# Two cross-attention layers on eight cores: the second layer's key and value projections moved from the kernel's start to late in layer 0

## The chip, the cores and the metric

The kernel runs on the 8 cores of one Trainium2 chip. Each core computes one of 8 batch elements, with no exchange between cores. The metric is the device time of one execution in microseconds (us), that of the slowest core.

## The reference, cut to what matters

Per batch element x is 100x512 and the context 361x512, all float32. Both layers read the same context.

```python
def layer0(x, ctx):                       # 16 heads of 32
    a = layer_norm(ctx, gamma, beta)
    Q, K, V = heads(x @ Wq.T), heads(a @ Wk.T), heads(a @ Wv.T)
    p = softmax(where(mask, Q @ K.T * 32**-0.5, -inf))
    return x + tanh(gate) * (merge(p @ V) @ Wo.T)

def layer1(x, ctx):                       # 32 query heads of 16, 8 key/value heads
    q, k, v = x @ Wq + bq, ctx @ Wk + bk, ctx @ Wv + bv
    p = softmax(q @ k.T * 16**-0.5 + mask)
    y = merge(p @ v) @ Wo + bo + x
    return layer_norm(y) * gamma + beta
```

Layer 1's keys and values come from the raw context, so they depend on nothing that layer 0 computes.

## The kernel before, in words

Everything is written out by hand: one program for each engine, ordered by semaphores. The context comes twice: by tokens (`ctx_tok`, 3 tiles of 121 tokens, 256 KB each with their padding, one transfer each: `ctx0` to `ctx2`) for layer 0's normalisation, and turned (`ctxT`, 512 features over partitions, 728 KB) for layer 1's projections.

**SP** (L301 to L354) issues all loads on one queue, in the order of the list at L317: `ctxT`, `wk1` and `wv1` (728, 256 and 256 KB), the three token tiles, `cols` (constants, 151 KB), `mask0` (35 KB), `xT` (200 KB), `wq0_first` (half of layer 0's query weights, 512 KB), `wk0_first` (a quarter of the key weights, 256 KB), `wq0_rest` (512 KB), `wk0_rest` (768 KB), `wv0_first` and `wv0_rest` (512 KB each), then `wo0`, `wq1`, `mask1`. Then SP waits for `k1_hi` and `k1_lo` and stacks layer 1's keys through DRAM (`stack`, L308: two writes to `k_park`, three reads to `k1_stack`), loads `rows` and `wo1`, waits for all of `v0`, and so on.

**TensorE** (L357 to L683) is the engine whose order is written out most finely. It runs 14 warm-up matmuls on zeros (L435), layer 1's keys (`k1`, L440, 4 matmuls of 128x362, 8 passes in the trace), then `values1(0)`, the turning of context tiles 0 and 1 (`turn_context`, L451), `values1(1)`, tile 2, `values1(2)` (4 matmuls of 128x128, 8 passes, for each tile). Then `queries0((0, 1))` (L371), `keys0(0)` (L380), `queries0((2, 3))`, `scores0(0)` (L484), `keys0(1)`, and from there a hand-made interleaving (L531 to L568) of key projections, turns of the probabilities (`turns`, L422), value projections `values0` (three-pass float32r matmuls, L364), scores and products. `scores0(3)` stands at L551, the last third of `values0(2)` at L557, `values_by_probs0(0)` at L559. Layer 1's scores begin at L605 and need `k1_stack`.

**VectorE**: statistics of each context tile (L814, 816), the normalisation of all three only after all statistics (L821), the split of `aT` in high and low parts (L825), then the six additions that put layer 1's values with their bias into `v1` (L831 to L841), then `keys0(0)` copied out, and maxima and copies per head group. **ScalarE**: `k1` out of its bank (L735), `aT` out of four banks (L738), `q0` (L741), the high part of `wk0` (L744), then of the first half of `wv0` (L746), and only then the first exponentials (L756); the second half of `wv0` follows at L757. **GpSimd**: reciprocal roots, mask, low parts of `wv0` (L975), `k1_hi` and `k1_lo` (L980, L982), then the expanded reciprocals (L988).

Of the kernel before, what the change touches and what calls it, by code (L numbers as in the profile page):

```python
# [21 lines left out]
P = 128  # L22
# [114 lines left out]
def layers_kernel(nc, ctx_d, cols_d, xT_d, wq0_d, wk0_d, mask0_d, wv0_d, ctxT_d, wk1_d, wv1_d, rows_d, wo0_d, wq1_d,  # L137
                  mask1_d, wo1_d, out_d):
    ctx = ExitStack()
    with ctx:  # L140
# [13 lines left out]
        CTX_BANKS = [banks[0], banks[1], banks[2], banks[6]]  # L154
        V1_BANK = TURN[1]
        Q0_BANK, Q1_BANKS = TURN[0], [*TURN, OUT, FILL_A]
# [145 lines left out]
        def _(sp):  # L302
            half = slice(0, NC // 2), slice(NC // 2, NC)

            def load(name, dst, src):
                sp.dma_start(dst, src).then_inc(loaded[name], 16)  # L306
# [10 lines left out]
            for name, dst, src in (  # L317
                    ("ctxT", ctxT[:, :, :], ctxT_d), ("wk1", wk1[:, :, :], wk1_d), ("wv1", wv1[:, :, :], wv1_d),
                    *((f"ctx{t}", ctx_tok[:, t, :], ctx_d[:, t, :]) for t in range(KT)), 
                    ("cols", cols[:, :], cols_d), ("mask0", mask_u8[0:TQ, :], mask0_d), ("xT", xT[:, :, :], xT_d),  # L320
                    ("wq0_first", wq0[:, half[0], :], wq0_d[:, half[0], :]),
                    ("wk0_first", wk0[:, 0, :, :], wk0_d[:, 0, :, :]),
                    ("wq0_rest", wq0[:, half[1], :], wq0_d[:, half[1], :]),
                    ("wk0_rest", wk0[:, 1:NC, :, :], wk0_d[:, 1:NC, :, :]),
                    ("wv0_first", wv0[:, half[0], :], wv0_d[:, half[0], :]),
                    ("wv0_rest", wv0[:, half[1], :], wv0_d[:, half[1], :])):
                load(name, dst, src)

            load("wo0", wo0[:, :, :], wo0_d)
            load("wq1", wq1[:, :, :], wq1_d)  # L330
            load("mask1", mask1[:, :, :], mask1_d)
            sp.wait_ge(stack_zero, 1)
            sp.wait_ge(k1_hi_ready, 1)
            sp.wait_ge(k1_lo_ready, 1)
            stack([k1_hi[:, :], k1_lo[:, :]], k_park, k_parked, k1_stack[:, :, :], DH1, (0, 1, 0), k1_stacked)
            load("rows", rows[:, :], rows_d)
            load("wo1", wo1[:, :, :], wo1_d)
            sp.wait_ge(v0_ready, KT)
# [18 lines left out]
        def _(pe):  # L357
# [31 lines left out]
            def values0(t, part=(0, 1)):  # L389
                ins = three_pass(V0_BANKS[t][0:KP, :], lambda i: [a[:, i, t * KP:(t + 1) * KP] for a in (aT_hi, aT_lo)],  # L390
                                 lambda i: (wv0_hi[:, i, :], wv0_lo[:, i, :]), NC, part)
                if part[0] == part[1] - 1:
                    ins.then_inc(v0_done, 1)

            def turn(n, job):
# [16 lines left out]
                if n < 2:  # L412
                    pe.wait_ge(v1_ready, 1)
                    pe.wait_ge(q0_ready, 2)
# [22 lines left out]

            pe.wait_ge(loaded["ctxT"], 16)
            pe.wait_ge(loaded["wk1"], 16)
            for c in range(NC):  # L440
                ins = nc.tensor.matmul(FILL_B[:, 0:KN], wk1[:, c, :], ctxT[:, c, 0:KN], start=(c == 0), stop=(c == NC - 1))
            ins.then_inc(k1_done, 1)
            pe.wait_ge(loaded["wv1"], 16)

            def values1(t):
                for c in range(NC):
                    ins = nc.tensor.matmul(V1_BANK[0:KP, t * P:(t + 1) * P], ctxT[:, c, t * KP:(t + 1) * KP], wv1[:, c, :],  # L447
                                           start=(c == 0), stop=(c == NC - 1))
                return ins

            def turn_context(t):  # L451
                pe.wait_ge(normed, t + 1)
                for c in range(NC):
                    ins = nc.tensor.transpose(CTX_BANKS[c][:, t * KP:(t + 1) * KP], ctx_tok[0:KP, t, c * P:(c + 1) * P],  # L454
                                              ident[0:KP, 0:KP])
                    if t == KT - 1:
                        ins.then_inc(ctx_turned, 1)


            values1(0)  # L460
            pe.wait_ge(loaded["cols"], 16)
            turn_context(0)
            turn_context(1)
            values1(1)
            turn_context(2)
            values1(2).then_inc(v1_done, 1)
            pe.wait_ge(loaded["xT"], 16)
# [52 lines left out]
            def turns(*jobs):  # L520
                for job in jobs:
                    turn(TURN_OF[job], job)
# [5 lines left out]
            scores0(0)  # L528
            pe.wait_ge(k1_ready, 1)
            pe.wait_ge(loaded["wk0_rest"], 16)  # L530
# [18 lines left out]
            values0(1, (2, 3))  # L549
            turns(("head", 10), ("head", 11))  # L550
            scores0(3)  # L551
            scale(1)
            pe.wait_ge(v0_ready, 2)
            values0(2, (0, 3))
            values0(2, (1, 3))
            turns(("head", 12), ("head", 13))
            values0(2, (2, 3))  # L557
            turns(("head", 14), ("head", 15))
            values_by_probs0(0)  # L559
            values_by_probs0(1)  # L560
# [125 lines left out]
        def _(act):  # L686
# [46 lines left out]
            act.wait_ge(nbk_ready, 1)  # L733
            act.wait_ge(k1_done, 1)
            copy(k1[:, :], FILL_B[:, 0:KN], scale=-DH1 ** -0.5, bias=nbk1[:, :]).then_inc(k1_ready, 1)  # L735
            for c in range(NC):
# [28 lines left out]
            values0(1)  # L765
            evacuations(("head", 11), ("scale0", 1))
            exps(3)
# [14 lines left out]
        def _(dve):  # L782
# [47 lines left out]

            dve.wait_ge(loaded["cols"], 16)  # L831
            dve.wait_ge(v1_done, 1)
            dve.wait_ge(v1_zero, 1)
            for t in range(KT):
                for e in range(2):
                    def half(ap):
                        return ap.rearrange("p (j e d) -> p j e d", e=2, d=DH1)[:, :, e, :]
                    ins = nc.vector.tensor_tensor(
                        v1[0:KP, t, :, e * DH1:(e + 1) * DH1].rearrange("p (j e) d -> p j e d", e=2)[:, :, e, :],
                        half(V1_BANK[0:KP, t * P:(t + 1) * P]), half(cols[0:KP, COLS["bv1"]]), ALU.add)  # L840
            ins.then_inc(v1_ready, 1)  # L841
            keys0(0)
# [32 lines left out]
            dve.wait_ge(turned, TURN_OF["scale0", 1] + 1)  # L875
            expand0(nc.vector, NC - 1).then_inc(expanded0_last, 1)
            evacuate_head(14)
            page0(0)
# [73 lines left out]
        def _(pool):  # L952
# [22 lines left out]
            for half in range(2):  # L975
                cs = slice(2 * half, 2 * half + 2)
                pool.wait_ge(wv0_hi_ready, half + 1)
                minus(nc.gpsimd, wv0_lo[:, cs, :], wv0[:, cs, :], wv0_hi[:, cs, :]).then_inc(wv0_lo_ready, 1)
            pool.wait_ge(k1_ready, 1)
            times(k1_hi[:, :], k1[:, :], 1.0).then_inc(k1_hi_ready, 1)  # L980
            pool.wait_ge(k1_hi_ready, 1)
            minus(nc.gpsimd, k1_lo[:, :], k1[:, :], k1_hi[:, :]).then_inc(k1_lo_ready, 1)  # L982

            for g in range(NC - 1):
                pool.wait_ge(inverted0, g + 1)
                if g >= 2:
                    pool.wait_ge(turned, TURN_OF["scale0", g - 2] + 1)
                expand0(nc.gpsimd, g).then_inc(expanded0, 1)  # L988
# [114 lines left out]
```

## Time and profile before

| | us |
|---|---|
| median of 3 runs | 97.2 (97.07 to 97.67) |
| the profiled execution's own time | 97.38 |
| its span on the slowest core (core 2), first to last instruction | 95.4 |
| spans of all 8 cores | 92.8 to 95.4 |
| PE busy on core 2 | 82.7 (87% of the span) |

The profile is one execution, read on each core. "PE" is TensorE's matmul, "PEld" its weight load, DVE VectorE, ACT ScalarE, POOL GpSimd, SP SyncE, whose DMA issues are marked SPq. PEclk is the granted TensorE clock as a share of 2.4 GHz, so 0.50 is 1.2 GHz. Between the 95.4 us of the span and the 97.38 us of the execution lie 1.98 us outside of all instructions.

### The profile page before, as it was taken

What the parts mean: (1) busy time and instruction counts of PE and PEld (TensorE: products, weight loads), DVE (VectorE), ACT (ScalarE), POOL (GpSimd) and SP (SyncE); (2) the same over time, 40 slices, a digit from 0 to 9 for tenths busy, and PEclk for the clock granted to TensorE, in tenths of its full rate; (3) what the DMA queues carried; (4) which work ended last, traced back from release to release, by engine and by line L of the source; (5) the groups of instructions that cost most, each with busy time, mean ns of one, the idle gap of its engine ahead of it and who ended that gap; (6) DMA issues with size and microseconds to landing.
All of it is one profiled execution on the core that took longest, in us unless ns stands there. A gap on an engine that the chain in (4) does not pass through costs nothing.

```text
span 95.4 us, 2063 instructions; the slowest of 8 cores (92.8 to 95.4 us)
## 1 busy us (share of the span) xinstructions
PE 82.7 (87%) x751; PEld 68.2 (71%) x751; DVE 50.3 (53%) x165; ACT 45.0 (47%) x133; POOL 21.1 (22%) x38
## 2 busy tenths in 40 slices
PE   3975919999899999999999989999999999998600
PEld 3963619987559797686886889988798887766100
DVE  0000692593096592383853132479996887953370
ACT  5000030800589382496871102279999898921000
POOL 7600165000045970102950003110000210000020
PEclk9999996699999999999999999999999999999996
DMA  1898998999999604069997500042200000000003
GB/s 15 263 199 249 308 278 136 270 417 234 258 313 341 260 7 156 0 106 134 259 388 102 148 0 0 0 171 80 57 0 0 7 0 0 0 7 0 0 0 86
DMA packets 4292, 12.51 MB, mean 131 GB/s; under 512 B 616, under 2 KB 1960, under 8 KB 3852
## 3 DMA queue, kind: packets, MB, share of 16 engines
q1 hardware_dynamic: 4284, 12.39, 47.6%
q8 instruction: 6, 0.10, 0.5%
q14 instruction: 2, 0.02, 0.0%
HBM read 10.87 MB, written 0.99 MB: 124 GB/s over the span
## 4 chain that ended last, share of the span: by engine, by line
PE 65%; issue 12%; DMA 9%; DVE 6%; ACT 2%; SPq 1%; POOLq 1%; POOL 0%; DVEq 0%; ACTq 0%
PE bank L364 15%; PE bank L422 10%; DMA ctx_tok<-in_ctx 9%; PE bank L380 5%; PE bank L605 4%; PE bank L576 4%; PE bank L371 4%; PE bank L515 4%; PE bank L484 3%; PE bank L447 3%; PE bank L498 3%; PE bank L642 2%; DVE stats L816 2%; PE bank L454 2%; SPq L306 1%
## 5 line engine op out<-in xcount | busy, mean ns | idle before, releaser
L704 ACT ACTIVATE probs<-bank,nmax 128x361 f32<-128x361 f32 (+1 forms) x41 | 22.9, 569 | 3.0 <-DVE nmax L786 2.8
L786 DVE CUSTOM_DVE_ANT_0 bank<-bank,mask 128x361 f32<-128x361 f32 (+1 forms) x41 | 21.2, 549 | 5.0 <-PE bank L605 2.0
L422 PEld LDWEIGHTS bank<-cols,probs 128*121 128x121 f32 (+1 forms) x123 | 17.6, 184 | 2.1 <-issue 1.3
L422 PE MATMUL bank<-cols,probs 128*121 128x128 f32 (+1 forms) x123 | 18.7, 271 | 0.0
L282 DVE COPY probsT<-bank 121x384 f32<-121x384 f32 (+1 forms) x18 | 9.3, 514 | 6.1 <-PE bank L422 6.0
L688 ACT ACTIVATE probsT<-bank 121x384 f32<-121x384 f32 (+1 forms) x23 | 10.8, 471 | 1.9 <-PE bank L422 1.8
L605 PE MATMUL bank<-k_stack,q_stack 96*128 96x362 f32 x21 | 9.1, 435 | 0.2
L704 ACT ACTIVATION_READ_ACCUMULATOR probs<-bank,nmax 128x1 f32 (+1 forms) x41 | 8.6, 210 | 0.0
L816 DVE BATCH_NORM_STATS2 stats<-ctx_tok 121x6 f32<-121x512 f32 x3 | 2.1, 687 | 10.3 <-DMA ctx_tok<-in_ctx 10.3
L265 POOL TENSOR_TENSOR wv_lo<-wv,wv_hi 128x1024 fp32r<-128x1024 f32 x2 | 4.7, 2360 | 12.4 <-ACT wv_hi L688 12.4
L956 POOL TENSOR_TENSOR rstd<-moments,nhalf 121x1 f32<-121x1 f32 (+1 forms) x4 | 2.5, 637 | 17.8 <-DVE moments L811 17.8
L436 PE MATMUL bank<-v 128*128 128x128 f32 x28 | 4.9, 355 | 1.5 <-POOL v L962 1.5
L642 PE MATMUL bank<-probsT,v 121*32 121x128 f32 x144 | 5.8, 276 | 0.0
L436 PEld LDWEIGHTS bank<-v 128*128 128x128 f32 x28 | 4.7, 267 | 1.5 <-POOL v L962 1.5
L786 DVE DVE_READ_ACCUMULATOR2_ANT nmax<- 128x1 f32 (+1 forms) x41 | 5.7, 140 | 0.0
L605 PEld LDWEIGHTS bank<-k_stack,q_stack 96*128 96x128 f32 x21 | 3.9, 187 | 2.0 <-ACT probs L704 1.2
L380 PE MATMUL bank<-aT,wk 128*128 128x362 f32 x16 | 5.3, 476 | 0.0
L731 ACT ACTIVATE tgate<-cols 128x1 f32<-128x1 f32 x1 | 0.2, 203 | 10.3 <-DMA cols<-in_cols 10.3
L364 PE MATMUL bank<-wv_hi,aT_hi 128*121 128x512 f32 x12 | 5.0, 415 | 0.0
L364 PE MATMUL bank<-wv_hi,aT_lo 128*121 128x512 f32 x12 | 4.9, 407 | 0.0
L688 ACT ACTIVATE scaleT<-bank 128x100 f32<-128x100 f32 (+2 forms) x7 | 1.9, 269 | 6.1 <-PE bank L425 4.3
L642 PEld LDWEIGHTS bank<-probsT,v 121*32 121x32 f32 x144 | 4.2, 109 | 0.9 <-issue 0.2
(108 smaller groups left out, 143.8 us busy)
## 6 DMA issues: line engine op xcount, KB each, us to landing
wo<-in_wo SPq DMA_DIRECT2D x2, 1024.0 KB, 14.9
wq<-in_wq SPq DMA_DIRECT2D x2, 512.0 KB, 10.3
wv<-in_wv SPq DMA_DIRECT2D x2, 512.0 KB, 14.6
wq<-in_wq SPq DMA_DIRECT2D x1, 1024.0 KB, 21.4
ctx_tok<-in_ctx SPq DMA_DIRECT2D x3, 256.0 KB, 8.3
wk<-in_wk SPq DMA_DIRECT2D x1, 768.0 KB, 12.8
ctxT<-in_ctxT SPq DMA_DIRECT2D x1, 728.0 KB, 6.7
mask<-in_mask SPq DMA_DIRECT2D x1, 722.0 KB, 23.4
```

Of the source, the lines that this page charges most:

```text
L265: return eng.tensor_tensor(out, whole, hi.bitcast(F32), ALU.subtract)
L282: copy(out, turn_bank(n)[0:KP, 0:KT * width].rearrange("p (t q) -> p t q", t=KT)).then_inc(out_of_turn[name], 1)
L364: ins = nc.tensor.matmul(out, l, r, start=(i == 0), stop=(i == n - 1))
L380: ins = nc.tensor.matmul(K0_BANKS[c][:, 0:KN], wk0[:, c, i, :], aT[:, i, 0:KN], start=(i == 0), stop=(i == NC - 1))
L422: ins = nc.tensor.transpose(turn_bank(n)[0:KP, t * width:(t + 1) * width], probs[0:width, i % NPROBS, t * KP:(t + 1) * KP], ident[0:width, ...
L436: nc.tensor.matmul(FILL_A[:, 0:P], zeros[:, 0:P], zeros[:, 0:P], start=True, stop=True)
L605: ins = nc.tensor.matmul(bank, q1_stack[:, kv, :, :].rearrange("r g q -> r (g q)")[:, place], k1_stack[:, kv, :], start=True, stop=True)
L642: ins = nc.tensor.matmul(OUT[32 * j:32 * (j + 1), i * P:(i + 1) * P], v1[0:KP, t, kv, :], probs_t, start=False, stop=(e == 1 and t == KT - 1),
L688: return nc.scalar.activation(out, in_, ACT.Identity, **affine)
L704: nc.scalar.activation(probs[0:rows_n, u % NPROBS, 0:TK], bank[0:rows_n, 0:TK], ACT.Exp, bias=nmax[0:rows_n, u:u + 1], scale=-1.0, accum_o ...
L786: nc.vector.tensor_tensor_reduce(out=bank[0:rows_n, 0:TK], in0=bank[0:rows_n, 0:TK], in1=mask, scale=scale, scalar=F32_MAX, op0=ALU.add, o ...
L816: nc.vector.bn_stats(stats[0:KP, t, :], ctx_tok[0:KP, t, :]).then_inc(stats_ready, 1)
```

## The change: what it does

The load list starts with the token tiles, `cols`, `xT` and `wq0_first`; `mask0` comes after `wq0_rest`; `ctxT`, `wk1`, `wv1` come after `wv0_rest`. `rows` and `wo1` are issued ahead of the wait for `k1_hi`. On TensorE `keys1()` runs between `turns(10, 11)` and `scores0(3)`, `values1()` between `turns(12, 13)` and the last third of `values0(2)`. Both write the bank `OUT`. The six additions of `v1` on VectorE, the copy of `k1` on ScalarE and `k1_hi`, `k1_lo` on GpSimd move to match. The 14 warm-up matmuls stay as they are.

```diff
-        V1_BANK = TURN[1]
+        K1_BANK, V1_BANK = OUT, OUT
...
             for name, dst, src in (
-                    ("ctxT", ctxT[:, :, :], ctxT_d), ("wk1", wk1[:, :, :], wk1_d), ("wv1", wv1[:, :, :], wv1_d),
                     *((f"ctx{t}", ctx_tok[:, t, :], ctx_d[:, t, :]) for t in range(KT)), 
-                    ("cols", cols[:, :], cols_d), ("mask0", mask_u8[0:TQ, :], mask0_d), ("xT", xT[:, :, :], xT_d),
+                    ("cols", cols[:, :], cols_d), ("xT", xT[:, :, :], xT_d),
                     ("wq0_first", wq0[:, half[0], :], wq0_d[:, half[0], :]),
                     ("wk0_first", wk0[:, 0, :, :], wk0_d[:, 0, :, :]),
                     ("wq0_rest", wq0[:, half[1], :], wq0_d[:, half[1], :]),
-                    ("wk0_rest", wk0[:, 1:NC, :, :], wk0_d[:, 1:NC, :, :]),
+                    ("mask0", mask_u8[0:TQ, :], mask0_d), ("wk0_rest", wk0[:, 1:NC, :, :], wk0_d[:, 1:NC, :, :]),
                     ("wv0_first", wv0[:, half[0], :], wv0_d[:, half[0], :]),
-                    ("wv0_rest", wv0[:, half[1], :], wv0_d[:, half[1], :])):
+                    ("wv0_rest", wv0[:, half[1], :], wv0_d[:, half[1], :]),
+                    ("ctxT", ctxT[:, :, :], ctxT_d), ("wk1", wk1[:, :, :], wk1_d), ("wv1", wv1[:, :, :], wv1_d)):
                 load(name, dst, src)
...
             load("mask1", mask1[:, :, :], mask1_d)
+            load("rows", rows[:, :], rows_d)
+            load("wo1", wo1[:, :, :], wo1_d)
             sp.wait_ge(stack_zero, 1)
             sp.wait_ge(k1_hi_ready, 1)
             sp.wait_ge(k1_lo_ready, 1)
             stack([k1_hi[:, :], k1_lo[:, :]], k_park, k_parked, k1_stack[:, :, :], DH1, (0, 1, 0), k1_stacked)
-            load("rows", rows[:, :], rows_d)
-            load("wo1", wo1[:, :, :], wo1_d)
...
                 if n < 2:
-                    pe.wait_ge(v1_ready, 1)
                     pe.wait_ge(q0_ready, 2)
...
+            def keys1():
+                pe.wait_ge(v0_ready, 1)
+                pe.wait_ge(loaded["ctxT"], 16)
+                pe.wait_ge(loaded["wk1"], 16)
+                for c in range(NC):
+                    ins = nc.tensor.matmul(K1_BANK[:, 0:KN], wk1[:, c, :], ctxT[:, c, 0:KN], start=(c == 0), stop=(c == NC - 1))
+                ins.then_inc(k1_done, 1)
+
+            def values1():
+                pe.wait_ge(k1_ready, 1)
+                pe.wait_ge(loaded["wv1"], 16)
+                for t in range(KT):
+                    for c in range(NC):
+                        ins = nc.tensor.matmul(V1_BANK[0:KP, t * P:(t + 1) * P], ctxT[:, c, t * KP:(t + 1) * KP], wv1[:, c, :],
+                                               start=(c == 0), stop=(c == NC - 1))
+                ins.then_inc(v1_done, 1)
...
-            values1(0)
             pe.wait_ge(loaded["cols"], 16)
-            turn_context(0)
-            turn_context(1)
-            values1(1)
-            turn_context(2)
-            values1(2).then_inc(v1_done, 1)
+            for t in range(KT):
+                turn_context(t)
...
             turns(("head", 10), ("head", 11))
+            keys1()
             scores0(3)
             scale(1)
...
             turns(("head", 12), ("head", 13))
+            values1()
             values0(2, (2, 3))
             turns(("head", 14), ("head", 15))
+            pe.wait_ge(v1_ready, 1)
             values_by_probs0(0)
...
-            evacuations(("head", 11), ("scale0", 1))
+            evacuate(TURN_OF["head", 11], ("head", 11))
+            act.wait_ge(k1_done, 1)
+            copy(k1[:, :], K1_BANK[:, 0:KN], scale=-DH1 ** -0.5, bias=nbk1[:, :]).then_inc(k1_ready, 1)
+            evacuate(TURN_OF["scale0", 1], ("scale0", 1))
...
             expand0(nc.vector, NC - 1).then_inc(expanded0_last, 1)
+            dve.wait_ge(v1_done, 1)
+            dve.wait_ge(v1_zero, 1)
...
             for g in range(NC - 1):
+                if g == 2:
+                    pool.wait_ge(k1_ready, 1)
+                    times(k1_hi[:, :], k1[:, :], 1.0).then_inc(k1_hi_ready, 1)
+                    pool.wait_ge(k1_hi_ready, 1)
+                    minus(nc.gpsimd, k1_lo[:, :], k1[:, :], k1_hi[:, :]).then_inc(k1_lo_ready, 1)
```

## Rows read from the trace of the kernel before

**Rows 1.** The page: busy tenths in 40 slices of the span, 2.385 us each.

```profile
PE   3975919999899999999999989999999999998600
```

**Rows 2.** Spans of the cores: us, mean granted clock.

```profile
core 2: 95.4 us, clock 0.972
...
core 5: 94.7 us, clock 0.986
core 6: 94.3 us, clock 0.992
```

**Rows 3.** Chain that ended last, core 2: start us, us, engine, line.

```profile
2.13 8.18 DMA ctx_tok<-in_ctx
...
15.06 1.67 PE bank L447 x8
...
18.89 1.76 PE bank L371 x16
...
26.18 2.63 PE bank L380 x8
...
43.83 0.62 PE bank L422 x6
44.45 0.80 PE bank L484 x8
```

**Rows 4.** Chains of core 6 and, last line, core 5.

```profile
15.14 0.88 PE bank L447 x8
...
17.30 1.76 PE bank L371 x16
...
17.88 1.76 PE bank L371 x16
```

**Rows 5.** Landing, core 6: wq loads (wq0_first shortest), wk loads (wk0_rest longest).

```profile
DMA to landing us min/median/max: 10.8/11.3/19.9
...
DMA to landing us min/median/max: 7.6/10.7/13.8
```

**Rows 6.** Window, core 6: us, busy, then PEclk, DMA share, GB/s.

```profile
2.00:9.00 7.00, 5.79 (x29) 5.62 (x28) 0.00 (x0) 0.02 (x1) 2.00 (x1) 1.00 0.89 226
```

**Rows 7.** Windows, core 2.

```profile
18.00:22.00 4.00, 4.00 (x27) 3.47 (x27) 3.72 (x14) 1.26 (x3) 0.00 (x0) 0.95 1.01 409
```

**Rows 8.** Timeline, core 6: issue of wq0_first, ScalarE's wait for wv0_first, PE's next step.

```profile
6.04 0.73 SPq L306 DMA_DIRECT2D wq<-in_wq  x1
...
25.78 1.06 ACT L688 ACTIVATE wv_hi<-wv 128x1024 fp32r<-128x1024 f32 x1 [0.85 <-DMA wv<-in_wv]
...
27.48 1.05 PE L422 MATMUL bank<-cols,probs 100*121 100x100 f32 x6 [0.26 <-issue]
```

**Rows 9.** First turns with PE's idle time before them, cores 5 and 7; core 7's clock.

```profile
14.70 1.02 PE L454 MATMUL bank<-cols,ctx_tok 121*128 121x121 f32 x8 [3.07 <-DVE ctx_tok L823]
...
13.82 1.35 PE L454 MATMUL bank<-cols,ctx_tok 121*128 121x121 f32 x8 [2.75 <-DVE ctx_tok L823]
...
15.00:16.00 1.00, 1.00 (x6) 1.00 (x6) 0.00 (x0) 0.00 (x0) 0.92 (x2) 0.50 1.01 410
```

**Rows 10.** Timeline, core 2: warm-up, third tile, v1 additions, k1, stacked scores.

```profile
1.53 4.91 PE L436 MATMUL bank<-v 128*128 128x128 f32 x28 [1.53 <-POOL v L962]
...
12.36 0.68 DVE L816 BATCH_NORM_STATS2 stats<-ctx_tok 121x6 f32<-121x512 f32 x1
...
13.36 1.61 DVE L823 TENSOR_SCALAR ctx_tok<-ctx_tok,moments,rstd 121x512 f32<-121x512 f32 x3
...
20.98 0.87 DVE L838 TENSOR_TENSOR v<-bank,cols 121x64 f32<-121x64 f32 x6
...
34.21 0.97 POOL L265 TENSOR_TENSOR k_lo<-k,k_hi 128x362 fp32r<-128x362 f32 x1
...
48.21 0.18 DVE L796 RECIPROCAL rinv<-den 100x4 f32<-100x4 f32 x1
...
64.42 0.40 PE L605 MATMUL bank<-k_stack,q_stack 96*128 96x362 f32 x1
```

**Rows 11.** The page's DMA issues: count, KB each, us to landing.

```profile
k_stack<-k_park SPq DMA_DIRECT2D x3, 181.0 KB, 5.9
```

More of the change, by code:

```diff
@@ L436, in _ @@
                 nc.tensor.matmul(FILL_A[:, 0:P], zeros[:, 0:P], zeros[:, 0:P], start=True, stop=True)
[L438 to L445, printed above, removed]
-                for c in range(NC):
-                    ins = nc.tensor.matmul(V1_BANK[0:KP, t * P:(t + 1) * P], ctxT[:, c, t * KP:(t + 1) * KP], wv1[:, c, :],
-                                           start=(c == 0), stop=(c == NC - 1))
-                return ins
+            def keys1():
+                pe.wait_ge(v0_ready, 1)
+                pe.wait_ge(loaded["ctxT"], 16)
+                pe.wait_ge(loaded["wk1"], 16)
+                for c in range(NC):
+                    ins = nc.tensor.matmul(K1_BANK[:, 0:KN], wk1[:, c, :], ctxT[:, c, 0:KN], start=(c == 0), stop=(c == NC - 1))
[8 more added lines that the diff above has]
+                ins.then_inc(v1_done, 1)
             def turn_context(t):
@@ L528, in _ @@
             scores0(0)
-            pe.wait_ge(k1_ready, 1)
             pe.wait_ge(loaded["wk0_rest"], 16)
@@ L733, in _ @@
             act.wait_ge(nbk_ready, 1)
-            act.wait_ge(k1_done, 1)
-            copy(k1[:, :], FILL_B[:, 0:KN], scale=-DH1 ** -0.5, bias=nbk1[:, :]).then_inc(k1_ready, 1)
             for c in range(NC):
@@ L829, in _ @@
                 minus(nc.vector, aT_lo[:, c, 0:KPAD], aT[:, c, 0:KPAD], aT_hi[:, c, 0:KPAD]).then_inc(aT_lo_ready, 1)
[L831 to L841, printed above, removed]
             keys0(0)
@@ L876, in _, with half @@
             expand0(nc.vector, NC - 1).then_inc(expanded0_last, 1)
+            dve.wait_ge(v1_done, 1)
+            dve.wait_ge(v1_zero, 1)
+            for t in range(KT):
+                for e in range(2):
+                    def half(ap):
+                        return ap.rearrange("p (j e d) -> p j e d", e=2, d=DH1)[:, :, e, :]
+                    ins = nc.vector.tensor_tensor(
+                        v1[0:KP, t, :, e * DH1:(e + 1) * DH1].rearrange("p (j e) d -> p j e d", e=2)[:, :, e, :],
+                        half(V1_BANK[0:KP, t * P:(t + 1) * P]), half(cols[0:KP, COLS["bv1"]]), ALU.add)
+            ins.then_inc(v1_ready, 1)
             evacuate_head(14)
@@ L978, in _ @@
                 minus(nc.gpsimd, wv0_lo[:, cs, :], wv0[:, cs, :], wv0_hi[:, cs, :]).then_inc(wv0_lo_ready, 1)
[L979 to L982, printed above, removed]
             for g in range(NC - 1):
+                if g == 2:
[3 more added lines that the diff above has]
+                    minus(nc.gpsimd, k1_lo[:, :], k1[:, :], k1_hi[:, :]).then_inc(k1_lo_ready, 1)
                 pool.wait_ge(inverted0, g + 1)
```

## The prediction

> **What bounds the kernel now.** I read the page's slices first, then the spans of the cores, the chain that ended last, and windows and timelines of the cores that differ. The slices show two parts [rows 1]. In the first six slices (up to 14 us) PE has holes, with the DMA engines 0.89 busy in that time [rows 6]; from the seventh on PE is at eights and nines until the tail. So from the first queries to the middle of layer 1 every pass added to PE costs its own length, and every microsecond by which that block starts earlier is won. The reader is to see that the start is set by loads and the rest by PE.
>
> The chain of core 2 says how the start comes about [rows 3]: the first token tile lands at 2.13 + 8.18 = 10.31 us, and `queries0` begins at 18.89. From there each piece follows the last: `keys0(1)` at 26.18, the turns of heads 10 and 11 at 43.83, `scores0(3)` at 44.45. The span minus the start of `queries0` is 95.4 - 18.9 = 76.5 us on core 2 and 94.3 - 17.3 = 77.0 us on core 6 [rows 2 to 4]. I therefore work with the start of `queries0` on each core plus some 77 us; the slowest core is the time.
>
> **What is removed ahead of the start.** The three loads moved behind `wv0_rest` are 728 + 256 + 256 = 1240 KB, or 1.27 MB. Between 2 and 9 us, when they are moved, core 6 gets 226 GB/s [rows 6]: 1.27 / 0.226 = 5.6 us, and I take 5.7 for the shift of every load from `ctx0` to `wv0_rest`. The ends are 3.1 us, the price at the fastest rate seen (rival B), and 7 us, if the whole of that window goes with them. `mask0` moves by 35 KB, at most 0.2 us: nothing, as its 1.3 us of GpSimd work has some 4 us before the first maxima.
>
> On PE the early passes go too: 8 for the keys and 24 for the values. On core 6 one piece of `values1` beside the turns is 0.88 us at full clock, on core 2 it is 1.67 at the lower one [rows 3, 4]. They filled time in which PE waited for tiles or for `wq0_first`, except the last two on core 2.
>
> **What then sets the start, core by core.** Two conditions remain for `queries0`. (a) The turned context: statistics of the third tile, its normalisation and its turning. On core 2 that is 12.36 to 14.97 on DVE [rows 10], 2.6 us, and I add 0.5 for the last transposes. (b) `wq0_first`. On core 6 it is issued at 6.04 and lands 10.8 later, at 16.84 [rows 5, 8], against a start of 17.30 [rows 4]: 0.46 us of slack. After: 16.84 - 5.7 = 11.15. The turns, which ended before 17.30 - 0.88 = 16.4 there, end before 16.4 - 5.7 = 10.7, so (b) decides, and the gain at this point is 17.30 - 11.15 = 6.15 us.
>
> The next load that core 6 feels is `wv0_first`: ScalarE waits 0.85 us for it ahead of the first exponentials, and PE 0.26 us behind that [rows 8]. It moves by 5.7 while the start moves by 6.15, so ScalarE is 1.3 late instead of 0.85, and PE waits 0.7 instead of 0.26. Gain on core 6: 6.15 - 0.44 = 5.7 us. For core 5, whose start at 17.88 [rows 4] has some 0.7 us of slack over its `wq0_first`, it gives 6.3 us. On core 2 the start was late because of the tiles and the lower clock, not of `wq0_first`: with (a) as its bound, the third tile's statistics at 12.36 - 5.7 = 6.7 and 3.1 us on top give 9.8, a gain of 9 us, and it stops being the slowest. `wk0_rest` is issued 2 us after `wq0_first` and takes 13.8 instead of 10.8 [rows 5], so it lands 5 us behind it, and `keys0(1)` comes 7.3 us after the start [rows 3]: covered, with some 2 us left; without that cover it costs its lateness.
>
> **What is added.** `keys1`: 8 passes of 362 columns, as `keys0(1)`, which takes 2.63 us [rows 3] (2.46 where the passes follow without a switch): 2.55. `values1`: three pieces as the 0.88 us of core 6 [rows 4]: 2.65. Sum 5.2 us (ends 5.1 and 5.4), and nothing hides it: in this stretch PE stands at nines [rows 1] and the chain goes from piece to piece with no gap between 43.83 and 44.45 and `scores0(3)` [rows 3].
>
> The waits that come with it, and what is queued behind them:
> - `keys1` waits for `v0_ready` 1, which is there 5 us before PE comes, and for loads that by 5.5 MB of bytes land before 30 us. Nothing.
> - ScalarE waits for `k1_done` with the evacuation of scale 1 and exps(3) behind it. Those need scores that PE makes after `keys1` anyhow. The copy of 0.56 us fits under scores0(3) (0.80) [rows 3]. Nothing; if the cover were gone, up to 0.6 us.
> - DVE puts six additions, 0.87 us [rows 10], between `expand0` and head 14. DVE reaches its reciprocals at 48.21, under 4 us after scores0(3) began at 44.45 [rows 3, 10], while `values1` ends about 6 us after it. PE then has a third of `values0(2)` and two turns (0.62 [rows 3]) before it asks for `v1_ready`. The third is about 1 us by my estimate, so nothing; with the turns alone the wait would be 0.4 us.
> - GpSimd: `k1_hi`, `k1_lo` (the longer 0.97 us [rows 10]) now stand ahead of the third expansion, needed only 4 to 5 us later. Nothing.
> - SP: `rows` and `wo1` are moved past the wait and cost 0.9 us of issue at a time when SP is idle. The `k1` chain begins later: `keys1` at about 38.7 on core 2's scale shifted by 5.7, `k1_lo` about 5 us later, the parks at most as long as the stacks' 5.9 [rows 11], the stacks, and 1.3 of issue: near 57 us. The first user, the stacked scores at 64.42 [rows 10], moves to about 64: some 7 us of cover. `q1_zero` behind it on the queue waits for the last `v0`, near 49, and is issued when the stacks are.
>
> **Sum.** Core 6: 94.3 - 5.7 + 5.2 = 93.8. Core 5: 94.7 - 6.3 + 5.2 = 93.6. Core 2: 95.4 - 9 + 5.2 = 91.6. The slowest is near 93.8, or 1.6 us under the 95.4 of before; with the 1.98 us outside, 95.8 us against the profiled execution's 97.38. That execution lies 0.18 us over the median, so I put the median of the changed kernel at 95.6 us.
>
> **Rivals.**
> (A) The lower clock. Core 7 is idle for 2.75 us before the turns and then runs at 0.50; core 5 is idle for 3.07 us and its same turns take 1.02 us, not 1.35 [rows 9]. On core 2 `values1` beside the turns took 1.67 instead of 0.88 us [rows 3, 4], at the 1.2 GHz level for some 3.3 us. So idle time of this length brings the lower level on some cores. After the change the second hole closes, but PE has a hole between the warm-up, which ends at 6.44 [rows 10], and the first turns near 8, and one of about 1.5 us between the turns and `wq0_first`. Speaking against: no core dropped at the first hole of 1 to 2 us. If it comes on a core bound by loads, it costs 3.3 / 2 = 1.65 us, less the ScalarE wait of 0.7 that it hides: 96.6 to 97.2 us, say 97.0. The Trainium skill (TensorE: Matmul & The Clock Gate, "What's actually happening") has the lower level as the default and activity as what releases it. By that rule the emptier start is a risk; the traces show both outcomes.
>
> (B) Slower than before: the moved loads weren't worth 5.7 us. Place: the DMA queue ahead of `wq0_first`. Core 2 gets 409 GB/s between 18 and 22 us [rows 7]. If the three loads would have passed at that rate, the shift is 1.27 / 0.409 = 3.1 us, core 6 ends at 94.3 - 3.1 + 5.2 = 96.4 and the kernel at 98.2 us. It decides from a shift below 4.1 us, where core 6 comes to 95.4. Against it: the engines' share in 2 to 9 us is already 0.89 at only 226 GB/s [rows 6]. The Trainium skill (HBM Reference, "Specifications (TRN2)") gives some 358 GB/s for each core of a pair; by that figure the estimate of the shift would be 3.5 us and the result slower, near 97.8 us. The rows of this stretch are well under it.
>
> (C) The loads come sooner still. The token tiles no longer share the queue with `ctxT`, and if the holes in the flow go, the shift is about 7 us: core 6 ends at 92.5, the kernel at 94.3 us.
>
> **How the numbers follow.** Forecast 95.6 us with chance 0.50; A 0.22; B 0.08; C 0.20. The range goes from just under C to past A: 94.0 to 97.3 us, leaving out B and half of the extremes. About 1% (1.0 us) is what a measurement of this kernel can tell from no change. Faster by over 1% (under 96.2): nearly all of the forecast's 0.50, all of C, a small part of A: 0.72. Within 1% (96.2 to 98.2): most of A and a rest of the others: 0.17. Slower: B and an A that hits two stretches: 0.11.
>
> **What would show each step.** The first token tile lands near 4.5 us, `queries0` starts at 9.5 to 11.5 us on all cores and waits for the `wq` load on several. ScalarE waits near 1 us for `wv` ahead of the first exponentials. L364 between the turns starts 5 to 6 us earlier on the slow cores, and `values_by_probs0(0)` less than 1 us earlier. The moved matmuls are 2.5 and 2.65 us long with no PE wait on `k1_ready` or `v1_ready`. The granted clock is 1.00 from 5 to 20 us. It is wrong if `queries0` starts after 12.5 us, if the clock falls on the slowest core, or if PE waits for `v1_ready`.

## The result, and the profile after

Over 22 runs each the changed kernel takes 98.65 us (97.45 to 99.77), the kernel before 97.05 us (96.53 to 98.17). The ratio is 1.0149, with a 95% interval of 1.012 to 1.0179: slower by 1.5%, where 95.6 us was forecast and nothing over 97.3. The profiled execution took 98.64 us with a span of 96.2. Of the 98.64, 2.44 us lie outside of the span, against 1.98 before. Ratios leave out executions in which one half of the cores is over 1% behind the other at a lower clock or which are over 1.5% above the fastest (10 of these 22), so the medians of all 22 lie further apart than the ratio says.

First the page of the changed kernel (slowest core, core 2): busy tenths of PE and granted clock in 40 slices of 2.405 us.

```profile
PE   3997199989999999999999999999999999998600
...
PEclk9999855799999999999999999999999999999985
```

PE is at eights and nines from the sixth slice on, where before it was so from the seventh [rows 1]: the start did come earlier. But the fifth to eighth slice of the clock read 8, 5, 5, 7. The spans show which cores that hits (us, mean granted clock):

```profile
core 0: 93.4 us, clock 0.995
core 1: 93.7 us, clock 0.995
core 2: 96.2 us, clock 0.948
core 3: 96.2 us, clock 0.949
...
core 6: 96.2 us, clock 0.939
```

Three cores with a mean clock near 0.94 end at 96.2; the other five end at 93.4 to 94.4. Before, the slowest was at 95.4 with 0.972 [rows 2]. The chain that ended last on core 2 (start us, us, what) tells where the time lies:

```profile
3.08 8.83 DMA wq<-in_wq
12.04 3.71 PE bank L371 x16
15.75 3.63 PE bank L380 x8
19.38 1.78 PE bank L371 x16
...
40.72 2.46 PE bank L442 x8
43.17 0.80 PE bank L482 x8
...
46.72 2.64 PE bank L450 x24
49.36 0.94 PE bank L364 x4
50.30 0.62 PE bank L421 x6
50.91 1.17 PE bank L496 x48
```

`queries0((0, 1))` begins at 12.04 instead of 18.89 [rows 3], 6.85 us earlier. Its 16 passes then take 3.71 us where the same passes for the other pair take 1.78, and `keys0(0)` takes 3.63 us where the moved `keys1` (L442), as many passes of as many columns, takes 2.46. The last three lines show that no wait stands between `values1` (L450) and the products at L496. Now the timeline of core 2 (start us, us, instructions; in brackets the idle time before them and what ended it):

```profile
3.82 0.69 DVE L817 BATCH_NORM_STATS2 stats<-ctx_tok 121x6 f32<-121x512 f32 x1 [3.82 <-DMA ctx_tok<-in_ctx]
...
8.36 1.62 PE L457 MATMUL bank<-cols,ctx_tok 121*128 121x121 f32 x12 [0.49 <-DVE ctx_tok L824]
...
12.04 3.71 PE L371 MATMUL bank<-xT,wq 128*128 128x100 f32 x16 [2.07 <-DMA wq<-in_wq]
```

and its windows (us, then PE, PEld, DVE, ACT, POOL busy, granted clock, DMA share, GB/s):

```profile
8.00:10.00 2.00, 1.62 (x12) 1.23 (x12) 1.22 (x3) 0.53 (x3) 0.71 (x1) 1.00 1.03 191
10.00:12.00 2.00, 0.00 (x0) 0.00 (x0) 1.48 (x4) 2.00 (x4) 0.00 (x0) 0.79 0.96 370
12.00:14.00 2.00, 1.96 (x9) 1.99 (x10) 1.79 (x5) 0.06 (x1) 0.01 (x1) 0.50 1.19 398
...
16.00:18.00 2.00, 2.00 (x4) 1.01 (x3) 0.00 (x0) 0.00 (x0) 0.00 (x0) 0.50 1.00 259
18.00:20.00 2.00, 2.00 (x13) 1.54 (x11) 0.54 (x1) 0.00 (x0) 0.00 (x0) 1.00 0.94 337
```

The turns end at 9.98 and PE is empty for 2.07 us until `wq0_first` lands. In that hole the clock falls to 0.50 (1.2 GHz), and it stays there from 12 to 18 us though PE is busy all the time: the first 6 us of real work behind the hole run at half speed. The price is 3.71 - 2.00 for the queries (2.00 on core 0, below) and 3.63 - 2.46 for the keys, 2.9 us. On core 0 the same place looks like this:

```profile
11.67 2.00 PE L371 MATMUL bank<-xT,wq 128*128 128x100 f32 x16 [1.65 <-DMA wq<-in_wq]
...
19.94 1.06 ACT L688 ACTIVATE wv_hi<-wv 128x1024 fp32r<-128x1024 f32 x1 [0.42 <-DMA wv<-in_wv]
```

A hole of 1.65 us, no fall before the tail (the last 2 to 6 us, in which the clock is at 0.50 on every core of every profile), and an end at 93.4. On core 6 the order is another one:

```profile
8.86 2.32 PE L457 MATMUL bank<-cols,ctx_tok 121*128 121x121 f32 x12 [1.91 <-DVE ctx_tok L824]
12.06 3.71 PE L371 MATMUL bank<-xT,wq 128*128 128x100 f32 x16 [0.88 <-DMA wq<-in_wq]
```

Its clock is at 0.50 from about 9.2 us, just behind the first hole (the 1.91 us between warm-up and turns), and stays there until 16.1, so the queries are hit just as on core 2. Core 4 falls late in its first hole (2.35 us), but is at 0.50 only from 8.9 to 12.3 and ends at 94.0: there the slow passes fill time in which PE would have waited for `wq0_first`. So cores 2 and 3 fall in the second hole, cores 4 and 6 at the first.

### The profile page after: what moved, and what is told of

It is laid out like the page before. It is cut to its first block, busy times and chain, and to the rows that moved or that the text cites. A ratio compares the mean times of both kernels' runs of the same rounds, so it can differ in the third digit from the quotient of the medians.

```text
span 96.2 us, 2063 instructions; the slowest of 8 cores (93.4 to 96.2 us)
## 1 busy us (share of the span) xinstructions
PE 85.2 (89%) x751; PEld 69.8 (73%) x751; DVE 51.6 (54%) x165; ACT 45.1 (47%) x133; POOL 21.0 (22%) x38
## 4 chain that ended last, share of the span: by engine, by line
PE 67%; issue 12%; DMA 9%; DVE 2%; ACT 2%; SPq 2%; POOLq 1%; POOL 0%; DVEq 0%; ACTq 0%
PE bank L364 15%; PE bank L421 10%; DMA wq<-in_wq 9%; PE bank L380 7%; PE bank L371 6%; PE bank L605 4%; PE bank L576 4%; PE bank L513 4%; PE bank L482 3%; PE bank L450 3%; PE bank L496 3%; PE bank L442 3%; PE bank L642 2%; SPq L306 2%; ACT probs L704 1%
## 5 line engine op out<-in xcount | busy, mean ns | idle before, releaser
L435 PE MATMUL bank<-v 128*128 128x128 f32 x28 | 6.3, 427 | 1.5 <-POOL v L962 1.5
L371 PE MATMUL bank<-xT,wq 128*128 128x100 f32 x32 | 5.6, 350 | 2.1 <-DMA wq<-in_wq 2.1
L371 PEld LDWEIGHTS bank<-xT,wq 128*128 128x128 f32 x32 | 5.4, 261 | 2.5 <-issue 2.3
L435 PEld LDWEIGHTS bank<-v 128*128 128x128 f32 x28 | 6.0, 332 | 1.5 <-POOL v L962 1.5
L380 PE MATMUL bank<-aT,wk 128*128 128x362 f32 x16 | 6.5, 560 | 0.0
L793 DVE COPY kT<-bank 128x362 f32<-128x362 f32 x4 | 2.1, 534 | 7.4 <-PE bank L380 5.6
L380 PEld LDWEIGHTS bank<-aT,wk 128*128 128x128 f32 x16 | 3.6, 235 | 2.5 <-issue 1.6
```

The lines of the kernel that those rows point to most:

```text
L371: ins = nc.tensor.matmul(Q0_BANK[:, o * TQ:(o + 1) * TQ], wq0[:, c, o * P:(o + 1) * P], xT[:, c, :], start=(c == 0 and o == 0), stop=(c == ...
L380: ins = nc.tensor.matmul(K0_BANKS[c][:, 0:KN], wk0[:, c, i, :], aT[:, i, 0:KN], start=(i == 0), stop=(i == NC - 1))
L435: nc.tensor.matmul(FILL_A[:, 0:P], zeros[:, 0:P], zeros[:, 0:P], start=True, stop=True)
```

## The experiments

Two theories stood. **Clock**: the loads and the moved passes cost about what was forecast, and idle PE before the start lets the clock fall; filling the holes with work brings the time down. **Load order**: the moved loads bring less than the 5.1 us that the passes cost, whatever the clock does.

**1. Both holes filled.** Warm-up 20 matmuls instead of 14, and 8 matmuls on zeros between the turns and the wait for `wq0_first`. The function `fill(n)` issues n of the same zero matmuls as the warm-up.

```diff
-WARM_UP = 14
+WARM_UP = 20
...
             for t in range(KT):
                 turn_context(t)
+            fill(8)
             pe.wait_ge(loaded["xT"], 16)
```

> Changed kernel plus matmuls on zeros in TensorE's two idle stretches: warm-up 14 to 20, and 8 more between the last context turn and the wait for wq0_first. Theory T1 (the result is slower because on some cores TensorE idles near 7 and 10 to 12 us, falls to 1.2 GHz and stays there for up to 6.6 us, 3.3 us lost on the slowest core): granted clock 1.00 from 9 to 20 us on all or nearly all cores, queries0 still starts near 12 us, time 95.7 to 96.4 us, 2 to 3 us under the changed kernel. Rival T2 (the loads moved less than 5.7 us and that alone is the loss): the clock may be cured but the time stays above 97.5 us. Rival T3 (the moved projections cost more than their passes, through contention or waits): above 97.5 us as well, with the loss after 40 us.

96.37 us (96.00 to 97.47, 4 runs), ratio to before 0.9897 (0.9843 to 0.9951). No core falls to 0.50 before the tail, and the slowest ends at 94.7. The timeline of its core 2 has the zero matmuls at L439 and the same first queries:

```profile
9.63 1.96 PE L439 MATMUL bank<-v 128*128 128x128 f32 x16
11.92 2.00 PE L371 MATMUL bank<-xT,wq 128*128 128x100 f32 x16 [0.34 <-DMA wq<-in_wq]
```

2.00 us in place of 3.71, after a hole of 0.34 us. The clock theory holds for the bulk of the loss. But 96.4 is still 0.8 over the forecast, so it isn't all. The filler has a price of its own in this: in the mean of the cores `wq0_first` lands at 11.7 us and `queries0` starts 0.35 us later, as the zero matmuls are not always done.

**2. The same fill on the kernel before**, 10 matmuls between `values1(0)` and the first turn.

```diff
             values1(0)
+            fill(10)
             pe.wait_ge(loaded["cols"], 16)
```

> Kernel before plus 10 matmuls on zeros between values1(0) and the first context turn, where it idles 1.6 to 3.1 us. T1: the fall to 1.2 GHz on some of its cores near 12 to 15 us goes, worth up to 1.65 us on those cores: 96.0 us or 1.0 under before; if the loads set the slowest core instead, no difference (96.7 to 97.2). T2 and T3 say nothing of it; they expect 97.0.

Three of five executions had cores held near 0.81 (106.88 to 108.7 us), one had a single core 3 us behind the rest (99.61), and the last took 96.98 us: inconclusive, and repeated as experiment 12.

**3. A quarter of the moved work**, to price the passes alone. `keys1` and `values1` compute only chunk 0 of four; 24 of their 32 passes are left out, so layer 1's keys and values are partial sums.

```diff
-                for c in range(NC):
+                for c in range(1):
...
-                    for c in range(NC):
+                    for c in range(1):
```

> As e1_fill, but keys1 and values1 compute only the first of their four feature chunks, so three quarters of layer 1's key and value projections are left out (24 of 32 passes). If the added work costs just its passes on TensorE, 5.1 us in all (2.46 + 2.64), this is 0.75 x 5.1 = 3.8 us faster than e1_fill. T3: more than 4.5 us faster. If something else (the k1 chain, ScalarE) hid part of it: under 3.2 us.

93.16 us (92.75 to 93.76), ratio 0.9584 (0.950 to 0.9668); 3.2 us under experiment 1 in the medians and 3.9 in the profiled spans (94.7 to 90.8). Three quarters of 5.1 is 3.8, and the two readings lie on either side or near it: the moved passes cost about their own length, and little or nothing of it is hidden. Counted on each core from the start of `queries0` to the end, the mean is 82.1 us in experiment 1 and 78.1 here, 4.0 us.

**4. The load order of before**, the whole list with `mask0`, and else as in experiment 1 (warm-up 44, so that PE stays busy).

```diff
-WARM_UP = 20
+WARM_UP = 44
...
+                    ("ctxT", ctxT[:, :, :], ctxT_d), ("wk1", wk1[:, :, :], wk1_d), ("wv1", wv1[:, :, :], wv1_d),
                     *((f"ctx{t}", ctx_tok[:, t, :], ctx_d[:, t, :]) for t in range(KT)), 
...
-                    ("wv0_rest", wv0[:, half[1], :], wv0_d[:, half[1], :]),
-                    ("ctxT", ctxT[:, :, :], ctxT_d), ("wk1", wk1[:, :, :], wk1_d), ("wv1", wv1[:, :, :], wv1_d)):
+                    ("wv0_rest", wv0[:, half[1], :], wv0_d[:, half[1], :])):
```

> As e1_fill (with 44 warm-up matmuls, to keep TensorE busy to about 14 us) but with the load order of the kernel before: ctxT, wk1 and wv1 first. It measures what the load order is worth with the clock kept: the start of queries0 goes from near 12 back to 16.5 to 17.2 us. If the shift is 4.8 us (read from the landing of wq0_first, 16.6 to 11.8), the time is 4.5 to 5 us above e1_fill. At my forecast of 5.7 us, 5.5 or more above it. T2: 3.5 us or less above it.

100.82 us (100.50 to 101.43), ratio 1.0387 (1.0305 to 1.0468), which is 4.45 us over experiment 1. `queries0` starts at 15.98 to 17.44 against 11.77 to 12.36, 4.7 us later in the mean of the cores. The chain of its core 6:

```profile
1.53 12.29 PE bank L435 x88
13.82 1.24 PE bank L461 x12
15.06 1.79 PE bank L439 x16
16.86 1.76 PE bank L371 x16
```

Here the zero matmuls themselves set the start: they end at 16.86, and `wq0_first`, issued at 5.07 us and the shortest of the three `wq` loads, had landed at 15.57.

```profile
DMA to landing us min/median/max: 10.5/10.9/19.6
```

No core of this run waits for the load. So the landings say more than the starts: in the mean of the cores `wq0_first` lands at 16.1 us here and at 11.7 in experiment 1. The load order is worth about 4.4 us by this, and its price is 5.1 us of passes. So the other theory holds too, for a smaller part: the moved loads bring less than the passes cost.

**5 and 6. Which hole.** Only the second hole filled (warm-up 14, fill 8), then only the first (warm-up 20, no fill).

```diff
-WARM_UP = 20
+WARM_UP = 14
```

> Changed kernel plus only the 8 matmuls on zeros between the last context turn and the wait for wq0_first (warm-up 14 as before). If the idle stretch from 10 to 12 us is the one that costs the clock, this equals e1_fill (about 96.4 us, 1.0 us under before). If the stretch between the warm-up and the first turns does it, it stays near the changed kernel (98.5 us). If both add up, between: 97 to 98 us, with the fall near 9 us on some cores and near 11 to 12 us on none.

```diff
-            fill(8)
```

> Changed kernel plus only a warm-up of 20 instead of 14 matmuls. If the stretch from 10 to 12 us is what costs the clock: no change against the changed kernel, 98 to 98.7 us, with granted clock 0.50 from about 11.5 us on some cores. If the first stretch does it: near 96.4 us.

With the second alone filled: 97.52 us (95.89 to 101.25, 10 runs), ratio 0.9951 (0.9876 to 1.0025); the ratio rests on only four of them, so the median says more. In its profile two cores fall, at the first hole; core 3 ends last. Its timeline and one window:

```profile
9.64 2.65 PE L461 MATMUL bank<-cols,ctx_tok 121*128 121x121 f32 x12 [2.62 <-DVE ctx_tok L829]
12.09 2.31 PE L439 MATMUL bank<-v 128*128 128x128 f32 x16
14.23 1.93 PE L371 MATMUL bank<-xT,wq 128*128 128x100 f32 x16
```

```profile
10.00:12.00 2.00, 2.00 (x12) 2.00 (x11) 0.55 (x1) 0.21 (x1) 0.00 (x0) 0.50 0.81 307
```

The turns take 2.65 us instead of 1.4 to 1.6, and the filler behind them now delays the queries to 14.23: a filler sized for full clock becomes a cost when the clock has already gone. With the first alone filled: 97.51 to 105.64 us, median 99.17 of 4 runs, too few for a ratio. The profile has four cores at 0.50 from about 11.5 to 18 us and one for a shorter time. Its core 2:

```profile
12.18 3.71 PE L371 MATMUL bank<-xT,wq 128*128 128x100 f32 x16 [2.42 <-DMA wq<-in_wq]
```

The four end at 96.2 to 97.1, the cores that keep their clock at 93.1 to 94.0. So both holes can drop the clock. Left open, the second cost more here, since it lies straight ahead of the real work; core 6 of the changed kernel shows that a fall at the first can cost as much when it lasts. It takes both fills.

**7. ScalarE's wait for `wv0_first`.** As experiment 1, with the first exponentials ahead of the copies of `wv0`.

```diff
             key_weights_hi(3)
-            value_weights_hi(0)
...
             exps(0)
+            value_weights_hi(0)
+            evacuate(TURN_OF["head", 1], ("head", 1))
             value_weights_hi(1)
-            evacuations(("head", 1), ("head", 3))
+            evacuate(TURN_OF["head", 3], ("head", 3))
```

> e1_fill with ScalarE's order changed: the first four exponentials ahead of the high half of wv0, so that they no longer wait for wv0_first. If that wait (0.3 to 1.5 us on ScalarE, up to 0.9 us on TensorE) holds the slowest core of e1_fill, 0.4 to 0.9 us faster than e1_fill and TensorE without a wait at the first turns. If it was hidden: no difference.

96.94 us (96.16 to 97.17), ratio 0.9899 (0.9786 to 1.0012): nothing over experiment 1. The chain of core 7, the slowest at 95.3:

```profile
4.00 12.82 DMA wq<-in_wq
16.86 2.04 PE bank L371 x16
...
24.17 0.95 ACT wv_hi L693
25.19 4.74 POOL wv_lo L265 x2
30.07 3.01 PE bank L364 x12
```

The wait moved rather than went: GpSimd makes the low parts of both halves at once (4.74 us) and `values0` waits for them at 30.07. (The load at the head of this chain, issued at 4.00 us, is `wq0_rest`: `queries0((0, 1))` had begun at 12.09, and `queries0((2, 3))` waited 0.39 us for its weights. So on one core the second `wq` load took over as the bound for a moment.)

**8 and 9. Keys ahead of queries**, to start on `wk0_first` (256 KB) before `wq0_first` (512 KB) is there; 9 differs from 8 only in leaving ScalarE's order as in the changed kernel.

```diff
-                    ("cols", cols[:, :], cols_d), ("xT", xT[:, :, :], xT_d),
-                    ("wq0_first", wq0[:, half[0], :], wq0_d[:, half[0], :]),
+                    ("cols", cols[:, :], cols_d),
                     ("wk0_first", wk0[:, 0, :, :], wk0_d[:, 0, :, :]),
+                    ("xT", xT[:, :, :], xT_d),
+                    ("wq0_first", wq0[:, half[0], :], wq0_d[:, half[0], :]),
...
-            fill(8)
+            fill(3)
...
+            pe.wait_ge(loaded["wk0_first"], 16)
+            keys0(0)
             pe.wait_ge(loaded["xT"], 16)
             pe.wait_ge(loaded["wq0_first"], 16)
             queries0((0, 1))
-            pe.wait_ge(loaded["wk0_first"], 16)
-            keys0(0)
```

> e7_exps_first with the first key projection (keys0(0)) ahead of the queries and its weights ahead of xT and wq0_first in the queue; 3 instead of 8 fillers. TensorE then does useful work from about 10.6 us instead of waiting for wq0_first until about 12: if the wait for wq0_first is what bounds the start, 1.0 to 1.4 us faster than e7, about 94.7 us. If a later load (wk0_rest, wv0_rest) takes over as the bound: less than 0.5 us.

> keys0(0) and its weights ahead of the queries, as in e8, but ScalarE's order as in the changed kernel and e1_fill; warm-up 20, 3 fillers. TensorE starts useful work near 10.6 instead of 12 us. If the start is the bound: 1.0 to 1.4 us under the e1_fill kernel of this call. If wv0_first (landing near 20.5 us) is the bound once the start is earlier: ScalarE's wait for it grows from 0.3 to 1.5 us to 1.5 to 2.8 us and the gain is under 0.3 us.

Kernel 8 took 105.0 to 105.6 us in all 6 executions, kernel 9 took 104.65 to 105.11 in 7 of 8 and 95.74 in one. The spans of the profiled execution of kernel 9:

```profile
core 0: 102.2 us, clock 0.836
...
core 4: 92.7 us, clock 0.991
```

and two windows of its core 1:

```profile
10.00:14.00 4.00, 4.00 (x24) 3.00 (x22) 3.15 (x8) 2.29 (x4) 0.00 (x0) 1.00 1.02 337
...
18.00:22.00 4.00, 4.00 (x17) 2.16 (x18) 3.28 (x10) 3.23 (x9) 0.96 (x1) 0.81 1.02 393
```

Cores that keep their clock end near 92.6, about 1 us under those of experiment 11. But 13 of 14 executions took 104.65 us or more; in the two that were profiled, six and four cores go to 0.81 at about 15 us and stay there up to the tail. What the order is worth at full clock rests on one execution, and as a kernel it is no candidate.

**10 to 12. The three that matter, again, on one chip**: the changed kernel, experiment 1, experiment 2, 12 runs each (no edit but an unused constant).

> The changed kernel with nothing changed but a constant that no code reads, to have it beside the others on one chip. T1 (clock): in each execution at least one core has a granted clock under 0.965 in the mean and a span over 95.5 us, while cores with 0.985 and more end at 91 to 94 us; time 98.0 to 98.7 us.

> e1_fill again beside the changed kernel. T1: 96.0 to 96.8 us, 1.5 to 2.5 us under the changed kernel, no core's mean clock under 0.975. A rival in which the first result was the chip's state: within 0.5 us of the changed kernel.

> e2_before_fill again (kernel before plus 10 matmuls on zeros ahead of the first context turn). T1: the kernel before also pays for the clock on some cores (mean clock 0.96 to 0.975, spans over 95); with the fillers 96.0 to 96.6 us, 0.5 to 1 us under before. If its slowest cores are set by loads, no difference.

| kernel | us, median of 12 (range) | ratio to before, 95% interval |
|---|---|---|
| 10: changed | 98.25 (97.34 to 98.81) | 1.0133 (1.009 to 1.0177) |
| 11: changed, both holes filled | 96.42 (95.64 to 96.72, and two at 108.8) | 0.9929 (0.9891 to 0.9966) |
| 12: before, hole filled | 98.63 (97.29 to 99.06, and five at 105.8 to 108.6) | 1.0088 (1.0044 to 1.0131) |

Ten and eleven repeat the first reading: 1.8 us for idle time filled with zeros. In the profile of 10 the clock falls early on five of eight cores, in that of 11 on none. Core 1 of kernel 10, granted clock in 40 slices:

```profile
PEclk9999755799999999999999999999999999999985
```

Twelve was a miss: filling the kernel before was expected to help. Its early clock is indeed full on all cores, and `queries0` starts at 16.25 us in the mean of them, against 17.37 in the profile of before; but it became slower. Its core 0, slowest at 95.4, chain and windows:

```profile
59.89 4.02 DMA q_park<-q_lo
...
64.76 2.95 DMA q_stack<-q_park
```

```profile
60.00:68.00 8.00, 6.44 (x40) 5.27 (x39) 6.42 (x21) 7.20 (x23) 0.00 (x0) 1.00 0.30 92
68.00:70.00 2.00, 2.00 (x50) 1.77 (x54) 1.67 (x5) 1.38 (x5) 0.00 (x0) 0.63 0.00 0
```

The loss sits in layer 1: the write of its queries to DRAM takes 4.0 us (2.20 in the chain of core 6 before), PE has 1.6 us of holes between 60 and 68 us, and the clock falls behind them. The same is seen on core 7 of this execution (4.15 us) and on core 0 of experiment 2's (4.12 us). Why the write is longer there, and whether it explains the median, stays open.

## Why the prediction was wrong, step by step

- **What bounds the kernel** (every pass costs its length, every microsecond of an earlier start is won): right. The span minus the start is 93.4 - 11.67 = 81.7 us on core 0, against 76.5 and 77.0 before plus the 5.1 that came in.
- **The moved passes**, 5.2 us: measured 2.46 + 2.64 = 5.10, and experiment 3 confirms that nothing hides them. The waits costed at nothing (`k1_ready`, `v1_ready`, GpSimd, SP) cost nothing: no gap stands in the chain from 40.72 to 50.91 but ones that were there before.
- **The shift of the loads**, one figure of 5.7 us for all of them: over-sized for the one that counts. The first token tile did move by more, from 10.31 to 3.82 us on core 2 (4.5 was forecast). But `wq0_first` lands at 3.08 + 8.83 = 11.91 there, and on core 6 at 3.08 + 8.9 = 11.98 against 16.84: a shift of 4.9. Over the eight cores of the two profiles it is 3.2 to 5.4 us, 4.5 in the mean. `queries0` starts at 11.35 to 12.06, not at 9.5 to 11.5; core 6 gains 17.30 - 12.06 = 5.2 us where 6.15 was forecast. The bytes were divided by the rate of one stretch, 226 GB/s [rows 6], as if all that is behind them kept its own rate. It did not. Between the first tile and `wq0_first` lie nearly the same bytes in both kernels, and on core 2 they take 4.7 us before (10.31 to 15.03, see below) and 8.1 after (3.82 to 11.91). Two windows of core 2, before and after:

```profile
8.00:14.00 6.00, 3.54 (x16) 2.46 (x16) 3.46 (x11) 0.86 (x3) 1.59 (x3) 1.00 0.98 289
...
4.00:10.00 6.00, 5.49 (x31) 4.81 (x29) 4.27 (x12) 0.53 (x3) 1.98 (x3) 1.00 0.95 184
```

  Why the loads run at 184 GB/s when they come first was not tested. The Trainium skill gives each core of a pair 358 GB/s (HBM Reference, "Specifications (TRN2)"); by an estimate from that figure the shift would be 3.5 us. The measured 4.9 on core 6 lies between this and the row's 5.7, the 3.2 of core 2 below both.
- **ScalarE's lateness for `wv0_first`**, 1.3 us with 0.44 of it on PE: right for core 6 once the clock holds (1.52 us in experiment 1), smaller on the other cores (0.24 to 1.09 there, 0.42 on core 0 of the changed kernel), and gone on cores 2 and 6 of the changed kernel, where the slow stretch hides it. Experiment 7 shows that it is not worth a change of order.
- **Core 2 stops being the slowest**: wrong. The bound (a), the turned context, is met at 9.98 as forecast (9.8), but then core 2 waits for `wq0_first` like the others and starts at 12.04. The prediction did not work out the second condition for this core. Its trace of before has it, issued at 6.03 and the shortest of three:

```profile
DMA to landing us min/median/max: 9.0/11.6/21.4
```

  That is 15.03 us, or 9.3 with the forecast shift; the shift on this core was 3.2 us, so it is again the size of the shift that failed.
- **The granted clock is 1.00 from 5 to 20 us**: wrong, and the largest term. It was there as rival A, with the right mechanism and the right two holes, but the forecast had it at nothing, and A at 0.22 of chance and 1.65 us, both too small. The size came from the 3.3 us that core 2 had spent at 1.2 GHz before [rows 3, 4]; after, it is 6 us at half speed, 2.9 us. The prediction has one chance for the whole kernel and counts no cores, but the metric is the slowest of eight: over the 22 runs of the changed kernel 73 of 176 readings of a core have a mean clock under 0.965, at least one in every execution, and such cores have a median span of 96.0 us. Before, 6 readings of 358 are that low. The rule of the Trainium skill that the lower level is the default and activity releases it (TensorE: Matmul & The Clock Gate, "What's actually happening") agrees with what the experiments did to it: work without use, put in the holes, keeps the level.
- **The sum.** 95.6 as forecast, + 0.8 for the later start (experiment 1 and 11 are at 96.4), + 1.8 to 2.2 for the clock (10 against 11, and 98.65 against 96.4): 98.2 to 98.6. So the clock is the larger part of the 3.05 us by which the forecast was off. Without its loss the exchange is even on the average core: from the profile of before to that of experiment 1 the mean start of `queries0` goes from 17.37 to 12.04 us and the mean span from 94.14 to 94.13, so 5.3 us of earlier start pay for 5.1 us of passes and little else. What the forecast had down as a gain of 1.6 us was nothing in the mean.

The best version seen is the changed kernel with both holes filled, 0.7% under before (0.9929, 0.9891 to 0.9966, and 0.9897 in its first 4 runs). Why it gains is not shown. Before has three cores that lose their clock in the same place (cores 2, 3 and 7 of its profile, with means of 0.969 to 0.972), but experiment 12 takes that loss away and gains nothing. What the profiles do show is that the cores lie closer together: `queries0` starts at 11.77 to 12.36 us in experiment 1 and at 16.41 to 18.73 before, and the slowest span is 94.7 us instead of 95.4 at the same mean. Two of its 16 executions took 108.8 us.

## What to carry to other kernels

Work that waits for nothing and stands ahead of a load-bound start is not free to move: it was cover for TensorE's clock, so price its removal as the idle time it leaves, and price the lower clock over the first real work behind the hole, not over the hole. Where the metric is the slowest of many cores, a thing that happens to each with a modest chance (73 of 176 readings) happens to one of them nearly always. Bytes taken off the head of a queue do not move every load behind them by the same time (6.5 us for the first tile on core 2, 3.2 for `wq0_first`), so do not price the last of them by the rate of one stretch.

## What the runs showed of the hardware

**The length of the hole does not decide alone.** In one execution PE is idle ahead of `queries0` for 2.07 us on core 2 (falls), 1.65 on core 0 and 2.31 on core 5 (neither falls); in experiment 10 core 1 falls in one of 1.28 us. The stretch at 0.50 is of two lengths: some 3.4 us on core 2 of the kernel before and core 4 after, and some 6.8 us on cores 2, 3 and 6 after, with PE busy in most of it. Why it is longer there was not settled.

**The recorded clock of the first microseconds is no guide.** It reads 1.00 from the start, but the 28 passes of the warm-up take from 4.76 us (core 3) to 6.34 us (core 2) in the same execution, while the same passes take 0.11 us each once warm (16 in 1.79 us in the chain of experiment 4).

**0.81 for a few microseconds.** In the changed kernel's profile cores 4 to 7 have it from about 22 to 30 us, as core 6 here (a window of its trace):

```profile
24.00:26.00 2.00, 2.00 (x14) 1.84 (x13) 1.42 (x6) 2.00 (x7) 1.21 (x1) 0.81 1.01 322
```

Cores 5 and 7, which have only this, end at 93.9 and 94.4 against 93.4 and 93.7 for cores 0 and 1, and counted from the start of `queries0` they take 82.0 and 83.1 us against 81.7 and 81.8, so its price is at most some 1.4 us. None of it is in the profile of experiment 10. The Trainium skill (TensorE: Matmul & The Clock Gate, "Seeing it yourself") ties this level to dense matmuls on three cores of a die and has it take the whole die. The profile of kernel 9 agrees, with cores 0 to 3 at it; that of kernel 8 does not, with cores 6 and 7 at it (102.6 and 102.4 us) and cores 4 and 5 of the same die not (92.8 and 93.6 us), and in four more of kernel 9's eight executions only two cores of a die have it (by their mean clock, 0.83). Experiments 8 and 9, in which matmuls of 362 columns come first, fell to it nearly always; that it is their density, and not something else of that order, was not tested.
